# Moving the projections, copies and silus of a Mamba mixer within its iterations

## The chip, the cores and the metric

The kernel runs on one core of a Trainium2 chip. The metric is device time in microseconds. Engines are named as in the profile: PE (TensorE, matmuls), DVE (VectorE), ACT (ScalarE), POOL (GpSimd) and SP (which only issues DMAs here).

## The reference

All is float32. Four sequences of 2048 positions with 512 features go through a feed-forward block, a Mamba mixer and again the feed-forward block. Only the mixer is touched by the change:

```python
x_in = inp - mean(inp)                    # inp is the layernormed input, 4 x 2048 x 512
x, z = split(x_in @ W_in, 2)              # 1024 inner features each
x = silu(conv(x, 4 taps per feature) + conv_b)
Bm, Cm = split(x @ W_x, 2)                # 16 states each
delta = softplus(x @ W_dt + b_dt)
# for every feature d and state s, over time t:
h = exp(delta * A) * h + delta * Bm * x   # the scan
y = sum_s(h * Cm) + x * D
out = (y * silu(z)) @ W_out + inp
```

## The kernel before

The mixer (`mixer_phase`) works on chunks of 256 positions, 32 in all, 8 per sequence. Features lie on the partitions, in ND = 8 blocks `b` of 128. The 16 states of a block go in NG = 4 groups `g` of 4. So a chunk has NU = 32 iterations `n = 4 b + g`. In each iteration one group of one block is exponentiated, scanned and summed:

- POOL makes `mx_dbu` (L816) for four states, and multiplies the last two states of three iterations ago by C (L797). It may be up to four iterations ahead of the scan.
- ACT makes exp(delta A) for the four states, two at a time ("halves" 0 and 1), into one of three PSUM banks `mx_ps_da` (L944). Half h of iteration n is number p = 2 n + h, and its bank is p modulo 3. The bank of half 1 of iteration n was last that of half 0 of iteration n-1. It is free only when DVE has multiplied it by C (`mx_hc`, L1042) and ACT has copied the last column (`keep_psum`, L896). A second copy (`keep`, L878) saves the last column of the states that lie in SBUF; it waits for DVE's last scan of the iteration.
- DVE scans (L1030: two states of half 0, one of half 1, then `mx_hc`, then the other one of half 1).
- PE sums the states by products with an identity (L1177, L1186), three and four iterations behind.

`mx_hc` has four buffers, so DVE in iteration n waits until PE has done its sums of iteration n-1.

Beside this, each engine does parts of the next chunks at fixed iterations. They are written as lists of iterations relative to a chunk's start (`IN_AT`, `GATE_AT`, `DT_AT`, ...), negative ones lying in the chunks before, and `due` looks up what an iteration holds. For a block b: the input product of PE (`input_product`, L1126), the four taps of the convolution on DVE one iteration later (`conv`, L995 and L1002), the gate product (`gate_product`, L1134) and its copy to SBUF by ACT (`copy_z`, L845), and the delta product (`dt_product`, L1153), read by ACT two iterations later (`relu`, L863 and L864) and finished by `exp_neg` (L868), `log` (L872) and an addition on POOL (L788). These products go through two PSUM banks `mx_ps_m0` and `mx_ps_m1`. A third holds B and C and the output. Modulo 4, iterations hold:

| part | before |
|---|---|
| delta product (PE) | 0 |
| gate product (PE), copy of z (ACT) | 1, 2 |
| input product (PE), taps (DVE) | 3, 0 |
| skip and gating (DVE, L1008, L1016) | 1 |

Every eighth iteration (5 modulo 8) ACT loads another function table, runs silu over two blocks of z and two of u (L850, L838) and loads the first table again: "the table block" below. It stands at the iteration's end. Residual additions (L1021) are in iterations 9 and 20, output products (L1165) on PE in 2, 3, 6, 7, 11, 14, 15 and 18. The order on each engine is the order of the code, and semaphores do the rest. The loop body holds two chunks.

## Time and profile before

| what | us |
|---|---|
| median of 3 runs (lowest to highest) | 5637.62 (5636.91 to 5640.59) |
| the profiled execution, its own time | 5640.59 |
| its span in the profile | 5638.8 |
| PE busy | 5415.7 |
| DVE busy | 4953.1 |
| POOL busy | 4269.8 |
| ACT busy | 3483.3 |

The span runs from the first to the last instruction. Busy times are those in which an engine has an instruction at work; PE's ends are modelled, so its starts are the firmer numbers. "Waits" name the instruction that stood and the one that released it. The feed-forward phases lie before and behind the mixer and are the same in both kernels.

### The profile page before, as it was taken

Reading aid. Unit: us, or ns where it says so; the run is one execution under the profiler, and the core shown is the slowest. Engines: PE = TensorE matmul, PEld = TensorE weight load, DVE = VectorE, ACT = ScalarE, POOL = GpSimd, SP = SyncE. Lnnn points to the kernel's source line nnn. Section 1 sums busy time; section 2 is a strip of 40 time slices with the busy share of each in tenths; the row PEclk is TensorE's granted clock in tenths of the full one; section 3 lists DMA queues with packets and bytes.
Section 4 is the critical chain, followed back from the end, with each engine's and each line's share of the span. In section 5 each row is a group of like instructions: output and inputs, shape, how many; then the busy total and the mean of one; then the engine's idle time right before and its main releaser. Section 6 shows DMA issues by size and latency. Waiting matters only on the chain. (4 is left out here: it accounts for less than half of the span.)

```text
span 5638.8 us, 85025 instructions
## 1 busy us (share of the span) xinstructions
PE 5415.7 (96%) x23584; PEld 4381.7 (78%) x23584; DVE 4953.1 (88%) x8180; ACT 3483.3 (62%) x8814; POOL 4269.8 (76%) x2671
## 2 busy tenths in 40 slices
PE   7999889999999999999999999999999999979999
PEld 6777667877877778787878787877878787857887
DVE  6888669999999999999999999999999999966775
ACT  4444346766666667667667666766766676644443
POOL 2232249999999999999999999999999999931110
PEclk9999989999999999999999999999999999989999
DMA  2212131111111111111111111111111111121111
GB/s 83 90 67 89 60 118 38 42 42 43 50 49 61 46 43 42 42 42 43 42 47 42 43 42 50 57 53 47 42 43 42 43 42 43 46 94 53 56 56 45
DMA packets 140165, 298.66 MB, mean 53 GB/s; under 512 B 23425, under 2 KB 41889, under 8 KB 139681
## 3 DMA queue, kind: packets, MB, share of 16 engines
q1 hardware_dynamic: 139680, 293.09, 15.7%
q8 instruction: 196, 3.21, 0.2%
q14 instruction: 289, 2.36, 0.1%
HBM read 223.79 MB, written 69.27 MB: 52 GB/s over the span
## 5 line engine op out<-in xcount | busy, mean ns | idle before, releaser
L816 POOL TENSOR_TENSOR mx_dbu<-mx_bs,mx_du 128x1024 f32<-128x1024 f32 x1024 | 2415.1, 2359 | 41.4 <-POOL mx_du L809 32.8
L944 ACT ACTIVATE mx_ps_da<-mx_dl,mx_a 128x256 f32<-128x256 f32 x4096 | 1774.7, 464 | 72.4 <-DVE mx_hp L1030 37.9
L1030 DVE TENSOR_TENSOR_SCAN mx_hp<-mx_ps_da,mx_hst,mx_dbu 128x256 f32<-128x256 f32 x2048 | 1501.4, 733 | 0.3 <-ACT mx_ps_da L944 0.3
L1030 DVE TENSOR_TENSOR_SCAN mx_ps_da<-mx_ps_da,mx_hst,mx_dbu 128x256 f32<-128x256 f32 x2048 | 1417.7, 738 | 31.8 <-ACT mx_ps_da L944 18.5
L797 POOL TENSOR_TENSOR mx_hp<-mx_hp,mx_cs 128x512 f32<-128x512 f32 x1024 | 1303.8, 1273 | 4.9 <-ACT mx_hst L878 4.9
L1186 PE MATMUL mx_ps_y<-mx_hp,mx_ident 128*128 128x256 f32 x4096 | 1055.3, 380 | 0.0
L1177 PE MATMUL mx_ps_y<-mx_hc,mx_ident 128*128 128x256 f32 x4096 | 1051.4, 379 | 0.0
L1153 PE MATMUL mx_ps_m<-mx_u,mx_w_dt 128*128 128x256 f32 x4128 | 946.3, 383 | 36.7 <-issue 36.7
L1186 PEld LDWEIGHTS mx_ps_y<-mx_hp,mx_ident 128*128 128x128 f32 x4096 | 776.0, 190 | 173.7 <-issue 60.1
L1153 PEld LDWEIGHTS mx_ps_m<-mx_u,mx_w_dt 128*128 128x128 f32 x4128 | 792.3, 192 | 150.4 <-issue 42.2
L896 ACT ACTIVATE mx_hst<-mx_ps_da 128x2 f32<-128x2 f32 x1022 | 173.9, 170 | 1142.9 <-DVE mx_hc L1042 1124.8
L1177 PEld LDWEIGHTS mx_ps_y<-mx_hc,mx_ident 128*128 128x128 f32 x4096 | 779.5, 190 | 105.0
L1042 DVE TENSOR_TENSOR mx_hc<-mx_ps_da,mx_cs 128x512 f32<-128x512 f32 x1024 | 689.2, 673 | 147.4 <-PE mx_ps_y L1177 141.6
L1134 PE MATMUL mx_ps_m<-mx_hT,mx_w_in 128*128 128x256 f32 x2072 | 502.9, 385 | 46.5 <-DVE mx_u L1002 46.5
L1126 PE MATMUL mx_ps_m<-mx_hT,mx_w_in 128*128 128x259 f32 x2136 | 514.5, 383 | 3.8 <-DVE mx_w_in L987 2.6
L1126 PEld LDWEIGHTS mx_ps_m<-mx_hT,mx_w_in 128*128 128x128 f32 x2136 | 406.5, 191 | 121.8 <-issue 59.6
L201 POOL TENSOR_TENSOR f_rstd<-f_ve,f_half 128x4 f32<-128x4 f32 x48 | 48.5, 1011 | 597.8 <-DVE f_ve L330 597.4
L1134 PEld LDWEIGHTS mx_ps_m<-mx_hT,mx_w_in 128*128 128x128 f32 x2072 | 391.9, 192 | 123.6 <-DVE mx_u L1002 70.8
L1165 PE MATMUL mx_ps_m<-mx_w_out,mx_gy 128*128 128x512 f32 x1024 | 480.7, 592 | 0.8 <-DVE mx_xo L1021 0.8
L1002 DVE SCALAR_TENSOR_TENSOR mx_u<-mx_ps_m,mx_cw,mx_u 128x256 f32<-128x256 f32 x798 | 379.6, 476 | 18.3
L209 POOL TENSOR_TENSOR f_dsh<-f_xhT 128x2048 f32<-128x2048 f32 x32 | 117.4, 3669 | 355.4 <-ACT f_xhT L249 355.4
L788 POOL TENSOR_TENSOR mx_dl<-mx_dl,mx_en 128x256 f32<-128x256 f32 x257 | 186.8, 727 | 235.0 <-ACT mx_en L872 232.4
(93 smaller groups left out, 6833.4 us busy)
## 6 DMA issues: line engine op xcount, KB each, us to landing
mx_bs<-bc_scratch SPq DMA_DIRECT2D x132, 512.0 KB, 3.7
mx_cs<-bc_scratch SPq DMA_DIRECT2D x132, 512.0 KB, 4.2
mx_hT<-hT_scratch SPq DMA_DIRECT2D x34, 518.0 KB, 4.0
f_x<-in_L_attn_inp SPq DMA_DIRECT2D x16, 1024.0 KB, 5.2
xs_scratch<-f_x SPq DMA_DIRECT2D x16, 1024.0 KB, 4.4
hT_scratch<-f_h2T SPq DMA_DIRECT2D x16, 1024.0 KB, 5.5
mx_xo<-xs_scratch SPq DMA_DIRECT2D x32, 512.0 KB, 5.4
x_scratch<-mx_xo SPq DMA_DIRECT2D x32, 512.0 KB, 5.3
```

The lines of the kernel that those rows point to most:

```text
L797: G.tensor_tensor(h, h, cs[:, g, SD:SG, :], ALU.mult).then_inc(s_pr, 1)
L816: G.tensor_tensor(dbu[:, n % NM], bs[:, g], bcast(du[:, b % 2, :], SG), ALU.mult).then_inc(s_m1, 1)
L944: ins = A.activation(ps_da[DA_BANK[p]][:, k, :], dl[:, b % NL, :], ACT.Exp, scale=a_sb[:, b, s:s + 1])
L1002: V.scalar_tensor_tensor(out=q, in0=in_bank(b)[:, step:step + T], scalar=cw[:, step, b:b + 1], in1=q, op0=ALU.mult, op1=ALU.add).then_inc( ...
L1030: ins = V.tensor_tensor_scan(da if half == 0 else hp[:, n % NH, k, :], da, dbu[:, n % NM, s, :], hst[:, b, SG * g + s:SG * g + s + 1], ALU ...
L1042: V.tensor_tensor(hc[:, n % NC, :, :], ps_da[DA_BANK[2 * n]][:, :, :], cs[:, g, 0:SD, :], ALU.mult).then_inc(s_m2, 1)
L1126: ins = M.matmul(in_bank(b)[:, 0:TH], w_in_sb[:, f, b * P:(b + 1) * P], hT[:, cp, f, :], start=(f == 0), stop=(f == NB - 1))
L1134: ins = M.matmul(m_bank(b)[:, 0:T], w_in_sb[:, f, DI + b * P:DI + (b + 1) * P], hT[:, cp, f, PAD_L:PAD_L + T], start=(f == 0), stop=(f == ...
L1153: ins = M.matmul(m_bank(b)[:, 0:T], w_dt_sb[:, k, b * P:(b + 1) * P], u[:, cp, k, :], start=(k == 0), stop=(k == ND - 1))
L1165: ins = M.matmul(ps_c[:, :], gy[:, cp, b, j * P:(j + 1) * P], w_out_sb[:, b, :], start=(b == 0), stop=(b == ND - 1), skip_group_check=True)
L1177: ins = M.matmul(ps_y[b % 2][:, 0:T], ident[:, :], hc[:, n % NC, k, :], start=(g == 0 and k == 0), stop=False, skip_group_check=True)
L1186: ins = M.matmul(ps_y[b % 2][:, 0:T], ident[:, :], hp[:, n % NH, k, :], start=False, stop=(g == NG - 1 and k == SG - SD - 1), skip_group_c ...
```

## The change

The gate product moves two iterations earlier, to 3 modulo 4, and the input product two iterations earlier, to 1 modulo 4 (with the taps in 2 and the copy of z in 0 modulo 4). The input product now takes the same PSUM bank as the other products of its block, and so the order of use of a bank is gate, input, delta: the gate product waits for a `relu`, the input product for a copy of z, the delta product for the taps. The table block moves one iteration earlier, to 4 modulo 8, and does u before z. The state copy `keep` moves from behind the exponents of half 1 to ahead of them.

```diff
--- before.py
+++ after.py
@@ -628,12 +628,12 @@
         mean_w = hp[:, 0, 0, 0:P]
 
 
-        IN_AT = [NG * b - NU - 9 for b in range(ND)]
-        GATE_AT = [NG * b - 11 for b in range(ND)]
+        IN_AT = [NG * b - NU - 11 for b in range(ND)]
+        GATE_AT = [NG * b - 13 for b in range(ND)]
         BC_AT = [-10]
         DT_AT = [NG * b - 8 for b in range(ND)]
-        U_SILU_AT = [2 * NG * k - NU - 3 for k in range(ND // 2)]
-        Z_SILU_AT = [2 * NG * k - 3 for k in range(ND // 2)]
+        U_SILU_AT = [2 * NG * k - NU - 4 for k in range(ND // 2)]
+        Z_SILU_AT = [2 * NG * k - 4 for k in range(ND // 2)]
         YG_AT = [NG * b + NG + 5 for b in range(ND)]
         OUT_AT = [NU + 2, NU + 3, NU + 6, NU + 7, NU + 11, NU + 14, NU + 15, NU + 18]
         OUT_PARTS = len(OUT_AT) // TJ
@@ -663,9 +663,6 @@
 
         def m_bank(b):
             return ps_m[b % 2]
-
-        def in_bank(b):
-            return ps_m[(b + 1) % 2]
 
         ps_c = ps_m[2]
 
@@ -937,6 +934,11 @@
                             bank_scanned(i, p)
                         else:
                             keep_psum(i, p)
+                        if half == 1:
+                            if n >= KEEP_LAG:
+                                keep(i, n - KEEP_LAG)
+                            elif not is0(i):
+                                keep(i - 1, NU + n - KEEP_LAG)
                         if before(p) % 2 == 0:
                             psum_kept(i, p)
                         for k in range(SD):
@@ -946,10 +948,6 @@
                         if half == 0:
                             for bb, s in due(DT_AT, n, i, RELU):
                                 relu(i + s, bb)
-                    if n >= KEEP_LAG:
-                        keep(i, n - KEEP_LAG)
-                    elif not is0(i):
-                        keep(i - 1, NU + n - KEEP_LAG)
                     for bb, s in due(GATE_AT, n, i, ZCOPY):
                         copy_z(i + s, (par + s) % 2, bb)
                     for bb, s in due(BC_AT, n, i, COPY):
@@ -960,10 +958,10 @@
                         log(i + s, bb)
                     if due(U_SILU_AT, n, i):
                         A.preload_act_table_set("silu_and_others")
+                        for k, s in due(U_SILU_AT, n, i):
+                            silu_u(i + s, (par + s) % 2, k)
                         for k, s in due(Z_SILU_AT, n, i):
                             silu_z(i + s, (par + s) % 2, k)
-                        for k, s in due(U_SILU_AT, n, i):
-                            silu_u(i + s, (par + s) % 2, k)
                         A.preload_act_table_set("natural_log_exp_and_others")
 
             def epilogue():
@@ -992,14 +990,14 @@
                 q = u[:, cp, b, :]
                 if step == 0:
                     dve.wait_ge(s_pi, ND * c + (b + 1))
-                    V.tensor_scalar(q, in_bank(b)[:, 0:T], cw[:, 0, b:b + 1], cb[:, b:b + 1],
+                    V.tensor_scalar(q, m_bank(b)[:, 0:T], cw[:, 0, b:b + 1], cb[:, b:b + 1],
                                     ALU.mult, ALU.add).then_inc(s_c0, 1)
                     return
                 if step == 1:
                     dve.wait_ge(s_c0, ND * c + (b + 1))
                 else:
                     dve.wait_ge(s_cv, (KC - 2) * ND * c + ((KC - 2) * b + step - 1))
-                V.scalar_tensor_tensor(out=q, in0=in_bank(b)[:, step:step + T], scalar=cw[:, step, b:b + 1],
+                V.scalar_tensor_tensor(out=q, in0=m_bank(b)[:, step:step + T], scalar=cw[:, step, b:b + 1],
                                        in1=q, op0=ALU.mult, op1=ALU.add).then_inc(s_cq if step == KC - 1 else s_cv, 1)
 
             def with_skip(c, cp, b):
@@ -1113,23 +1111,26 @@
 
             def input_product(c, cp, b):
 
-                if is0(c) and b < 2:
+                if not is0(c):
+                    pe.wait_ge(s_zc, ND * (c - 1) + (b + 1))
+                elif b >= 2:
+                    pe.wait_ge(s_cq, b - 1)
+                else:
                     pe.wait_ge(s_cen, 2 * DI // 512)
-                elif is0(c):
-                    pe.wait_ge(s_cq, b - 1)
-                elif not (isinstance(c, int) and c == 1 and b == 0):
-                    pe.wait_ge(s_rl, ND * (c - 1) + b)
                 if b == 0:
 
                     pe.wait_ge(s_ht[cp], 8 * (c - cp) + 16)
                 for f in range(NB):
-                    ins = M.matmul(in_bank(b)[:, 0:TH], w_in_sb[:, f, b * P:(b + 1) * P], hT[:, cp, f, :],
+                    ins = M.matmul(m_bank(b)[:, 0:TH], w_in_sb[:, f, b * P:(b + 1) * P], hT[:, cp, f, :],
                                    start=(f == 0), stop=(f == NB - 1))
                 ins.then_inc(s_pi, 1)
 
             def gate_product(c, cp, b):
 
-                pe.wait_ge(s_cq, ND * (c + 1) + b)
+                if is0(c) and b < 2:
+                    pe.wait_ge(s_cq, ND - 1 + b)
+                else:
+                    pe.wait_ge(s_rl, ND * c + (b - 1))
                 for f in range(NB):
                     ins = M.matmul(m_bank(b)[:, 0:T], w_in_sb[:, f, DI + b * P:DI + (b + 1) * P], hT[:, cp, f, PAD_L:PAD_L + T],
                                    start=(f == 0), stop=(f == NB - 1))
@@ -1147,7 +1148,7 @@
 
             def dt_product(c, cp, b):
 
-                pe.wait_ge(s_zc, ND * c + (b + 1))
+                pe.wait_ge(s_cq, ND * (c + 1) + (b + 1))
                 pe.wait_ge(s_u, ND * (c + 1))
                 for k in range(ND):
                     ins = M.matmul(m_bank(b)[:, 0:T], w_dt_sb[:, k, b * P:(b + 1) * P], u[:, cp, k, :],
```

Line numbers on the engines shift by two or three: L944 is L946 in the changed kernel, L878 is L875, L1030 is L1028.

On ACT, around the first table block of a chunk (iteration 4 or 5; `mx_ps_da` with its bank number). Before:

```order
L944 ACTIVATE mx_ps_da1<-mx_dl,mx_a 128x256 x2
L896 ACTIVATE mx_hst<-mx_ps_da2 128x2
L944 ACTIVATE mx_ps_da2<-mx_dl,mx_a 128x256 x2
L878 ACTIVATE mx_hst<-mx_hp 128x2
L962 ACT_TABLE_LOAD
L850 ACTIVATE mx_gy<-mx_gy 128x512
L838 ACTIVATE mx_u<-mx_u 128x512
L967 ACT_TABLE_LOAD
L944 ACTIVATE mx_ps_da0<-mx_dl,mx_a 128x256 x2
```

After:

```order
L946 ACTIVATE mx_ps_da2<-mx_dl,mx_a 128x256 x2
L893 ACTIVATE mx_hst<-mx_ps_da0 128x2
L875 ACTIVATE mx_hst<-mx_hp 128x2
L946 ACTIVATE mx_ps_da0<-mx_dl,mx_a 128x256 x2
L842 ACTIVATE mx_gy<-mx_ps_m0 128x256
L960 ACT_TABLE_LOAD
L835 ACTIVATE mx_u<-mx_u 128x512
L847 ACTIVATE mx_gy<-mx_gy 128x512
L965 ACT_TABLE_LOAD
L946 ACTIVATE mx_ps_da1<-mx_dl,mx_a 128x256 x2
```

The block is one iteration earlier. The copy of z (L842) stands right ahead of it, and the state copy L875 ahead of the exponents into bank 0 instead of behind those into bank 2.

On DVE, from the `mx_hc` that ACT needed last before that block to the scan that needs the exponents behind it. Before (iteration 4 to the start of 6):

```order
L1042 TENSOR_TENSOR mx_hc<-mx_ps_da2,mx_cs 128x512
L995 TENSOR_SCALAR mx_u<-mx_ps_m0,mx_cw,mx_cb 128x256
L1030 SCALAR_TENSOR_TENSOR mx_hp<-mx_ps_da0,mx_hst,mx_dbu 128x256
L1002 SCALAR_TENSOR_TENSOR mx_u<-mx_ps_m0,mx_cw,mx_u 128x256 x3
L1030 SCALAR_TENSOR_TENSOR mx_ps_da1<-mx_ps_da1,mx_hst,mx_dbu 128x256 x2
L1030 SCALAR_TENSOR_TENSOR mx_hp<-mx_ps_da2,mx_hst,mx_dbu 128x256
L1042 TENSOR_TENSOR mx_hc<-mx_ps_da1,mx_cs 128x512
L1030 SCALAR_TENSOR_TENSOR mx_hp<-mx_ps_da2,mx_hst,mx_dbu 128x256
L1008 SCALAR_TENSOR_TENSOR mx_ps_y1<-mx_u,mx_d,mx_ps_y1 128x256
L1016 TENSOR_TENSOR mx_gy<-mx_ps_y1,mx_gy 128x256
L1030 SCALAR_TENSOR_TENSOR mx_ps_da0<-mx_ps_da0,mx_hst,mx_dbu 128x256 x2
```

After (iteration 3 to the start of 5):

```order
L1040 TENSOR_TENSOR mx_hc<-mx_ps_da0,mx_cs 128x512
L1028 SCALAR_TENSOR_TENSOR mx_hp<-mx_ps_da1,mx_hst,mx_dbu 128x256
L1028 SCALAR_TENSOR_TENSOR mx_ps_da2<-mx_ps_da2,mx_hst,mx_dbu 128x256 x2
L1028 SCALAR_TENSOR_TENSOR mx_hp<-mx_ps_da0,mx_hst,mx_dbu 128x256
L1040 TENSOR_TENSOR mx_hc<-mx_ps_da2,mx_cs 128x512
L1028 SCALAR_TENSOR_TENSOR mx_hp<-mx_ps_da0,mx_hst,mx_dbu 128x256
L1028 SCALAR_TENSOR_TENSOR mx_ps_da1<-mx_ps_da1,mx_hst,mx_dbu 128x256 x2
```

The taps, the skip and the gating no longer lie in this stretch.

On PE, iterations 0 to 3 of a chunk. Before:

```order
L1153 MATMUL mx_ps_m0<-mx_u,mx_w_dt 128x256 x8
L1186 MATMUL mx_ps_y1<-mx_hp,mx_ident 128x256 x2
L1177 MATMUL mx_ps_y1<-mx_hc,mx_ident 128x256 x2
L1134 MATMUL mx_ps_m1<-mx_hT,mx_w_in 128x256 x4
L1186 MATMUL mx_ps_y1<-mx_hp,mx_ident 128x256 x2
L1177 MATMUL mx_ps_y1<-mx_hc,mx_ident 128x256 x2
L1165 MATMUL mx_ps_m2<-mx_w_out,mx_gy 128x512 x2
L1186 MATMUL mx_ps_y1<-mx_hp,mx_ident 128x256 x2
L1177 MATMUL mx_ps_y1<-mx_hc,mx_ident 128x256 x2
L1165 MATMUL mx_ps_m2<-mx_w_out,mx_gy 128x512 x2
L1126 MATMUL mx_ps_m0<-mx_hT,mx_w_in 128x259 x4
```

After:

```order
L1154 MATMUL mx_ps_m0<-mx_u,mx_w_dt 128x256 x8
L1187 MATMUL mx_ps_y1<-mx_hp,mx_ident 128x256 x2
L1178 MATMUL mx_ps_y1<-mx_hc,mx_ident 128x256 x2
L1124 MATMUL mx_ps_m1<-mx_hT,mx_w_in 128x259 x4
L1187 MATMUL mx_ps_y1<-mx_hp,mx_ident 128x256 x2
L1178 MATMUL mx_ps_y1<-mx_hc,mx_ident 128x256 x2
L1166 MATMUL mx_ps_m2<-mx_w_out,mx_gy 128x512 x2
L1187 MATMUL mx_ps_y1<-mx_hp,mx_ident 128x256 x2
L1178 MATMUL mx_ps_y1<-mx_hc,mx_ident 128x256 x2
L1166 MATMUL mx_ps_m2<-mx_w_out,mx_gy 128x512 x2
L1135 MATMUL mx_ps_m0<-mx_hT,mx_w_in 128x256 x4
```

Gate product (L1134, now L1135) and input product (L1126, now L1124) have changed places, with the bank that each writes.

## Rows read from the trace of the kernel before

**Rows 1.** The page of the kernel before, part 1: busy us, share of the span, instructions.

```profile
PE 5415.7 (96%) x23584; PEld 4381.7 (78%) x23584; DVE 4953.1 (88%) x8180; ACT 3483.3 (62%) x8814; POOL 4269.8 (76%) x2671
```

**Rows 2.** Instructions that write `mx_dbu` (times min/median/max in ns, first and last start).

```profile
L816 POOL TENSOR_TENSOR mx_dbu<-mx_bs,mx_du x1024: 2339/2358/2400, 775.8 to 4975.6; 128x1024 f32<-128x1024 f32 x171
```

**Rows 3.** Busy time in three chunks: stretch, its length, engines, granted clock, DMA share, GB/s.

```profile
2479.80:2609.90 130.10, 128.72 (x562) 104.83 (x561) 124.46 (x211) 91.03 (x250) 124.90 (x81) 1.00 0.14 45
2609.90:2742.00 132.10, 128.95 (x562) 104.71 (x561) 124.51 (x211) 91.04 (x250) 124.95 (x80) 1.00 0.14 45
1555.00:1691.10 136.10, 130.53 (x561) 105.97 (x561) 124.51 (x211) 91.12 (x250) 124.96 (x81) 0.99 0.14 45
```

**Rows 4.** Waits: engine, tile, line, releaser: us in total, times, longest.

```profile
ACT mx_hst L896 <- DVE mx_hc L1042: 1124.8, 775, 3.1
...
DVE mx_hc L1042 <- PE mx_ps_y L1177: 141.6, 136, 2.2
...
PEld mx_ps_m L1134 <- DVE mx_u L1002: 70.8, 64, 5.1
...
PEld mx_ps_m L1153 <- issue: 42.2, 15, 3.9
```

**Rows 5.** Timeline of PE: start, us, engine, line, operation, tiles, count, [idle before].

```profile
2490.28 1.99 PE L1134 MATMUL mx_ps_m<-mx_hT,mx_w_in 128*128 128x256 f32 x8 [1.38 <-DVE mx_u L1002]
```

**Rows 6.** Timeline of DVE around a table block (iterations 4 to 6).

```profile
2502.75 0.69 DVE L1042 TENSOR_TENSOR mx_hc<-mx_ps_da,mx_cs 128x512 f32<-128x512 f32 x1
2503.36 0.54 DVE L995 TENSOR_SCALAR mx_u<-mx_ps_m,mx_cw,mx_cb 128x256 f32<-128x256 f32 x1
...
2504.47 1.50 DVE L1002 SCALAR_TENSOR_TENSOR mx_u<-mx_ps_m,mx_cw,mx_u 128x256 f32<-128x256 f32 x3
...
2509.19 0.46 DVE L1008 SCALAR_TENSOR_TENSOR mx_ps_y<-mx_u,mx_d,mx_ps_y 128x256 f32<-128x256 f32 x1
...
2510.11 1.40 DVE L1030 TENSOR_TENSOR_SCAN mx_ps_da<-mx_ps_da,mx_hst,mx_dbu 128x256 f32<-128x256 f32 x2
```

**Rows 7.** Timeline of ACT, the same table block.

```profile
2504.80 1.28 ACT L962 ACT_TABLE_LOAD   x1
...
2507.26 1.28 ACT L967 ACT_TABLE_LOAD   x1
2508.56 0.87 ACT L944 ACTIVATE mx_ps_da<-mx_dl,mx_a 128x256 f32<-128x256 f32 x2
```

**Rows 8.** Timeline of DVE and ACT in a plain iteration.

```profile
2512.06 0.67 DVE L1042 TENSOR_TENSOR mx_hc<-mx_ps_da,mx_cs 128x512 f32<-128x512 f32 x1
...
2512.64 0.74 DVE L1030 TENSOR_TENSOR_SCAN mx_hp<-mx_ps_da,mx_hst,mx_dbu 128x256 f32<-128x256 f32 x1
2512.76 0.17 ACT L896 ACTIVATE mx_hst<-mx_ps_da 128x2 f32<-128x2 f32 x1
...
2512.97 0.88 ACT L944 ACTIVATE mx_ps_da<-mx_dl,mx_a 128x256 f32<-128x256 f32 x2
2513.30 1.38 DVE L1030 TENSOR_TENSOR_SCAN mx_ps_da<-mx_ps_da,mx_hst,mx_dbu 128x256 f32<-128x256 f32 x2
...
2513.78 0.19 ACT L878 ACTIVATE mx_hst<-mx_hp 128x2 f32<-128x2 f32 x1
2513.87 0.40 ACT L872 ACTIVATE mx_en<-mx_en 128x256 f32<-128x256 f32 x1
...
2514.58 0.72 DVE L1030 TENSOR_TENSOR_SCAN mx_hp<-mx_ps_da,mx_hst,mx_dbu 128x256 f32<-128x256 f32 x1
...
2515.23 0.67 DVE L1042 TENSOR_TENSOR mx_hc<-mx_ps_da,mx_cs 128x512 f32<-128x512 f32 x1
```

**Rows 9.** Timeline of DVE, the residual addition.

```profile
2526.84 0.69 DVE L1021 TENSOR_TENSOR mx_xo<-mx_ps_m,mx_xo 128x512 f32<-128x512 f32 x1
```

**Rows 10.** Timeline of DVE at the jump back of the loop.

```profile
2617.22 0.76 DVE L1030 TENSOR_TENSOR_SCAN mx_ps_da<-mx_ps_da,mx_hst,mx_dbu 128x256 f32<-128x256 f32 x1 [1.93 <-ACT mx_hst L878]
```

**Rows 11.** Busy time in 20 us after another jump back.

```profile
3660.00:3680.00 20.00, 16.51 (x63) 13.58 (x62) 16.59 (x29) 11.70 (x36) 19.47 (x13) 0.83 0.55 180
```

## The prediction

> **What bounds the kernel now.** I read the busy shares first [rows 1]. Over the whole span TensorE is at 96%, and DVE and POOL, idle in the feed-forward phases, are lower. The change touches only the mixer, which the one `mx_dbu` product per iteration delimits: 1024 of them start between 775.8 and 4975.6 us [rows 2]. So 1023 iterations take 4199.8 us, 4.105 us each, and a chunk of 32 takes 131.4 us. I then cut out two neighbouring chunks, from one first `mx_dbu` to the next [rows 3]. The reader is to see three engines close together: in the 130.1 us of the odd chunk PE is busy 128.7, POOL 124.9 and DVE 124.5, ACT only 91.0. The even chunk takes 132.1 us with the same work. Chunks alternate because the loop body holds two.
>
> PE has the least room. What it waits for in the mixer are two things [rows 4]: the gate product for the convolution on DVE (70.8 us in 64 waits, two a chunk) and "issue" at L1153, 42.2 us in 15, which is the jump back of the loop. DVE waits for PE 141.6 us in 136, always at `mx_hc`, about 4.4 us a chunk. ACT has its largest wait at the state copy L896 (1124.8 us): it is held by the three exponent banks, not by its own work. That wait is the place to look at, because it says that ACT's free time cannot be moved ahead at will.
>
> **PE: the gate product's wait.** Now the input product takes the buffer on which the gate product of the next block follows two iterations later, with the taps between. In the trace the gate product waits 1.38 us for the last tap, once more in each chunk [rows 5]. After the change a gate product waits for a `relu` early in the iteration before, and the input product, two iterations later, for the copy of z on ACT. That copy depends on DVE's `mx_hc` of one iteration earlier and nothing later than its last scan. So PE may run about 3 us further ahead of DVE. Worth at most the 70.8 us. The matmuls are the same in number and shape. Where PE has 128.7 of 130.1 us, taking the wait away can only help if nothing else takes longer than PE.
>
> **ACT: the table block moves into a short stretch.** A bank of exponents is reused after three halves, so ACT can prepare the second half of iteration n only when DVE has finished `mx_hc` of n-1, and it cannot go beyond. Every eighth iteration it then swaps tables, runs two silus and swaps back. I measure everything from the start of the last `mx_hc` that ACT needed.
>
> Before [rows 6, 7]: that `mx_hc` starts at 2502.75 (iteration 4). The block runs from 2504.80, and the exponents for iteration 6 run from 2508.56 to 2509.43, 6.68 us after. DVE wants them at 2510.11, 7.36 us after. It is covered with 0.68 us to spare, because DVE has in this stretch the four taps (0.54 and 1.50 us long) and the skip and gating (0.92 us, from 2509.19 to 2510.11).
>
> After, the block is one iteration earlier, in n = 4, 12, 20, 28, the taps are in n = 2 modulo 4 and the skip still in n = 1 modulo 4. So from `mx_hc` of iteration 3 DVE has only its last scan and one plain iteration before it wants the exponents of iteration 5. From the plain stretch [rows 8]: scan at +0.58, next iteration at +1.24, and a plain iteration is 15.23 - 12.06 = 3.17 us. DVE is there at +4.41.
>
> ACT in the same measure, from [rows 7, 8]: L896 starts at +0.70. The state copy L878 now stands ahead of the second exponents, and it needs DVE's last scan, over at +1.32. So it starts at +1.35. Exponents follow 0.10 later (as 13.78 to 13.87 after a copy), at +1.45, and the next ACT instruction stands 0.81 behind their start (12.97 to 13.78), +2.26. This is the copy of z, 0.36 us, to +2.62. Block start to first exponent is 2508.56 - 2504.80 = 3.76, so +6.40; two exponents take 0.87, over at +7.27. DVE waits from 4.41 to 7.3: 2.9 us. In iteration 20 the residual addition, whose iteration stays, lies in this stretch; it is 0.69 us long [rows 9], less the overlap of some 0.1 us that its neighbours show: 2.3 us there. A chunk: 3 x 2.9 + 2.3 = 11.0 us.
>
> In the other iterations the moved state copy costs nothing: the second exponents end at +2.33 and DVE wants them at 1.24 + 1.28 = +2.52. The order u before z is nothing either, both inputs are long there. The copy of z moves from n = 2 to n = 0 modulo 4 and is paid above. POOL's order doesn't change; it can be four iterations ahead and has 124.9 us of work.
>
> The Trainium skill speaks against this change more strongly: "ScalarE: Activation LUTs", What ACT_TABLE_LOAD costs, puts about 1.38 us of drain on top of each 1.28 us load. By an estimate from that page the block would be 2 x 2.66 + 1.24 = 6.6 us and each stall 2.8 us longer, some 360 us more in 128 blocks. The rows show 1.28 us for a load and 0.02 us to its neighbour, so I keep 3.76.
>
> **The sum.** DVE has 124.5 us of work a chunk [rows 3]. It stands 130.1 - 124.5 = 5.6 us, 4.4 of them for PE; of the 1.2 us of small gaps that are left I keep half, some 0.5 us. Its wait for PE goes, as PE with 128.7 us now has over 7 us of room. DVE is then alone on the path: 124.5 + 0.5 + 11.0 = 136.0 us. At the jump back DVE stood 1.93 us [rows 10]; with DVE on the path it stays, 15 times (as many as PE's waits for "issue" [rows 4]) by 2.0 us. Mixer: 32 x 136.0 + 30 = 4382 us, against 32 x 131.4 = 4203 (rounded up from the 1024 iterations). The first chunk has less skip and output work, take off 3: +176 us. The prologue holds the same products; I estimate it at 0, within 2 us either way (one tap sequence of some 2 us is all that the two products could gain or lose against one another). The profiled execution took 5640.6 us, its span 5638.8: 5640.6 + 176 = 5817. It was the slowest of three, 3.0 us above the median of 5637.6, and I take 5815.
>
> Bounds: if the moved copy costs no time the second exponents end as early as now (13.85 - 12.06 = +1.79 instead of 2.33), a stall is 2.35 and the chunk has 8.8 instead of 11.0: 70 us less, 5745. If ACT also waits for PE's gate product before the copy of z: I take its lateness from the 1.38 us of now [rows 5], in the two blocks of four where an output part goes ahead of it in the same iteration of PE, 2 x 1.38 x 32 = 88 us more, 5903. I see PE ahead there, so I stay near the middle.
>
> **Rivals.** (1) *Faster: PE was the bound and is freed.* For it: PE's 128.7 of 130.1 us, and 64 waits that disappear. It decides if the table block stays under cover, that is if ACT reached it 2.9 us earlier than I make it. Against: three banks and L896's wait. It would give 5637.6 - 70.8, about 5567. (2) *The waits add up.* The 11.0 us come on top while DVE's 4.4 us for PE stays (heavy groups of iterations keep PE late): 32 x 4.4 = 141 more, 5956. Against: a chunk 6 us longer lets PE catch up. (3) *PE's clock.* Shortly after a jump back the granted clock is 0.83 over 20 us in which PE is busy 16.5 [rows 11], a mixture of 1.2 and 2.4 GHz. PE will stand idle 136.0 - 128.7 = 7.3 us a chunk instead of 1.4. If that brought the mean grant to 0.90, 128.7 / 0.90 = 143 us a chunk and PE would bound again, 7 us above mine: about 6040. It decides below a mean of 128.7 / 136.0 = 0.95; one chunk at 0.99 took 136.1 us [rows 3], so dips do cost. The Trainium skill has this as "TensorE: Matmul & The Clock Gate", HAM oscillation: bursts with waits between them run at the low level again and again. The rows show the dip at the loop only, not at waits of 1.4 us. (4) *The stall is covered in part*, by waits that DVE would have had in the same place: 5660 to 5740.
>
> **Chances.** Forecast 0.75 (5745 to 5885); rival 4 0.08; rivals 2 and 3 together 0.10; rival 1 0.04; nothing to be seen 0.03. A measurement of this kernel can tell 0.2%, 11 us, from no change. Faster 0.04, same 0.03, slower 0.93. The range for 8 in 10 is 5735 to 5890: both bounds, a little of rival 4.
>
> **What would show it.** In the changed profile DVE's scan of the first half should wait for ACT's exponents (L1028 for L946) some 128 times, 2.9 us each in three of four, 350 us in all; the wait of `mx_hc` for PE should be nearly gone, and the wait of the gate product for `mx_u` with it. Chunks should take 136 and 138 us, DVE's busy 124.5 in each. The exponents should start 3.76 us after the table load, behind a copy of z. I am wrong if the stall is under 2 us, if DVE still waits over 100 us for PE, or if the chunk is shorter than 130 us.

## The result: 3.3% slower, and the profile after

The changed kernel takes 5827.31 us (median of 4, 5820.42 to 5832.01) against 5638.68 us (4 runs, 5636.91 to 5640.59). The ratio is 1.0334, 95% interval 1.0316 to 1.0351. The forecast was 5815 us.

The page after, part 1, which answers to [rows 1]:

```profile
PE 5458.8 (94%) x23592; PEld 4383.5 (75%) x23592; DVE 4946.0 (85%) x8184; ACT 3452.6 (59%) x8814; POOL 4272.3 (73%) x2671
```

DVE's work is the same (4946 against 4953 us), its share is down to 85%: the waits grew, not the work. PE is busy 43 us longer for the same matmuls, in part because its clock was low for longer (see "The jump" below). The start and end of the mixer [rows 2], and a pair of chunks cut as in [rows 3] (stretch, length, busy time of PE, PEld, DVE, ACT, POOL, granted clock, DMA share, GB/s):

```profile
L813 POOL TENSOR_TENSOR mx_dbu<-mx_bs,mx_du x1024: 2339/2358/2391, 772.8 to 5163.5; 128x1024 f32<-128x1024 f32 x171
```

```profile
3108.40:3244.40 136.00, 129.53 (x562) 104.37 (x561) 123.98 (x211) 90.03 (x250) 124.96 (x80) 1.00 0.14 44
3244.40:3383.60 139.20, 132.10 (x562) 106.28 (x561) 124.25 (x211) 90.18 (x251) 125.00 (x81) 0.98 0.14 43
```

1023 iterations took 5163.5 - 772.8 = 4390.7 us, 190.9 more than before. The whole loss lies in the mixer: the span of the profiled execution grew by 186.8 us, as the mixer also starts 3.0 us earlier. An odd chunk takes 136.0 us instead of 130.1, with PE and DVE both idle for longer. The waits (engine, tile, line, releaser: us in total, times, longest), against [rows 4]:

```profile
ACT mx_hst L875 <- DVE mx_hp L1028: 632.0, 884, 3.2
...
DVE mx_ps_da L1028 <- ACT mx_ps_da L946: 363.1, 146, 3.0
...
PEld mx_ps_m L1154 <- DVE mx_u L1000: 211.1, 112, 4.3
...
PEld mx_ps_m L1135 <- ACT mx_dl L861: 49.5, 35, 1.5
```

```profile
L1040 DVE TENSOR_TENSOR mx_hc<-mx_ps_da,mx_cs 128x512 f32<-128x512 f32 x1024 | 683.1, 667 | 6.9 <-PE mx_ps_y L1178 6.9
```

The reader is to see a wait of 363.1 us of DVE for ACT's exponents (18.5 us before), 6.9 us left of DVE's 141.6 us for PE at `mx_hc` (the last line, a group of instructions with the idle time before it at its end), and that PE's wait for the taps has not gone but moved: from the gate product (70.8 us) to the delta product (211.1 us). The gate product now waits 49.5 us for the `relu` (L861) instead. One table block, timeline of DVE and ACT in iterations 3 to 5, the counterpart of [rows 6 to 8]:

```profile
2581.82 0.67 DVE L1040 TENSOR_TENSOR mx_hc<-mx_ps_da,mx_cs 128x512 f32<-128x512 f32 x1
...
2583.17 0.21 ACT L875 ACTIVATE mx_hst<-mx_hp 128x2 f32<-128x2 f32 x1 [0.48 <-DVE mx_hp L1028]
2583.28 0.86 ACT L946 ACTIVATE mx_ps_da<-mx_dl,mx_a 128x256 f32<-128x256 f32 x2
...
2584.08 0.36 ACT L842 ACTIVATE mx_gy<-mx_ps_m 128x256 f32<-128x256 f32 x1
...
2584.46 1.28 ACT L960 ACT_TABLE_LOAD   x1
...
2588.22 0.87 ACT L946 ACTIVATE mx_ps_da<-mx_dl,mx_a 128x256 f32<-128x256 f32 x2
...
2589.13 0.76 DVE L1028 TENSOR_TENSOR_SCAN mx_ps_da<-mx_ps_da,mx_hst,mx_dbu 128x256 f32<-128x256 f32 x1 [2.82 <-ACT mx_ps_da L946]
```

`mx_hc` starts at 2581.82. The state copy L875 starts 1.35 us later, the exponents at +1.46, the copy of z L842 at +2.26, the block at +2.64, the next exponents at +6.40 and are over at +7.27; DVE scans at +7.31, after standing 2.82 us. Such an idle time is counted from the end of the instruction before, which lies some 0.1 us behind the start that its neighbour would have had.

### The profile page after: what moved, and what is told of

It reads as the page before. It is cut to its first block and busy times, and to the rows that moved or that the text cites. A ratio compares the mean times of both kernels' runs of the same rounds, so it can differ in the third digit from the quotient of the medians.

```text
span 5825.6 us, 85064 instructions
## 1 busy us (share of the span) xinstructions
PE 5458.8 (94%) x23592; PEld 4383.5 (75%) x23592; DVE 4946.0 (85%) x8184; ACT 3452.6 (59%) x8814; POOL 4272.3 (73%) x2671
## 5 line engine op out<-in xcount | busy, mean ns | idle before, releaser
L946 ACT ACTIVATE mx_ps_da<-mx_dl,mx_a 128x256 f32<-128x256 f32 x4096 | 1746.1, 461 | 3.5
L1028 DVE TENSOR_TENSOR_SCAN mx_ps_da<-mx_ps_da,mx_hst,mx_dbu 128x256 f32<-128x256 f32 x2048 | 1421.6, 740 | 373.6 <-ACT mx_ps_da L946 363.1
L1028 DVE TENSOR_TENSOR_SCAN mx_hp<-mx_ps_da,mx_hst,mx_dbu 128x256 f32<-128x256 f32 x2048 | 1503.8, 734 | 0.0
L1154 PE MATMUL mx_ps_m<-mx_u,mx_w_dt 128*128 128x256 f32 x4128 | 988.3, 394 | 184.8 <-DVE mx_u L1000 167.0
L1154 PEld LDWEIGHTS mx_ps_m<-mx_u,mx_w_dt 128*128 128x128 f32 x4128 | 804.3, 197 | 344.8 <-DVE mx_u L1000 211.1
L875 ACT ACTIVATE mx_hst<-mx_hp 128x2 f32<-128x2 f32 x1024 | 208.2, 203 | 632.0 <-DVE mx_hp L1028 632.0
L1135 PE MATMUL mx_ps_m<-mx_hT,mx_w_in 128*128 128x256 f32 x2080 | 495.5, 380 | 35.6 <-ACT mx_dl L861 35.4
L1124 PE MATMUL mx_ps_m<-mx_hT,mx_w_in 128*128 128x259 f32 x2136 | 514.3, 383 | 4.9 <-DVE mx_w_in L985 2.6
L1135 PEld LDWEIGHTS mx_ps_m<-mx_hT,mx_w_in 128*128 128x128 f32 x2080 | 390.8, 189 | 156.9 <-issue 59.7
L1124 PEld LDWEIGHTS mx_ps_m<-mx_hT,mx_w_in 128*128 128x128 f32 x2136 | 405.9, 190 | 70.5 <-DVE mx_w_in L985 3.4
```

What stands on the lines that cost most here:

```text
L946: ins = A.activation(ps_da[DA_BANK[p]][:, k, :], dl[:, b % NL, :], ACT.Exp, scale=a_sb[:, b, s:s + 1])
L1028: ins = V.tensor_tensor_scan(da if half == 0 else hp[:, n % NH, k, :], da, dbu[:, n % NM, s, :], hst[:, b, SG * g + s:SG * g + s + 1], ALU ...
L1124: ins = M.matmul(m_bank(b)[:, 0:TH], w_in_sb[:, f, b * P:(b + 1) * P], hT[:, cp, f, :], start=(f == 0), stop=(f == NB - 1))
L1135: ins = M.matmul(m_bank(b)[:, 0:T], w_in_sb[:, f, DI + b * P:DI + (b + 1) * P], hT[:, cp, f, PAD_L:PAD_L + T], start=(f == 0), stop=(f == ...
L1154: ins = M.matmul(m_bank(b)[:, 0:T], w_dt_sb[:, k, b * P:(b + 1) * P], u[:, cp, k, :], start=(k == 0), stop=(k == ND - 1))
```

## The experiments

Each is timed against the kernel before on the same chip; the medians of that were 5636.95, 5633.82 and 5635.16 us in the three sessions. Where two kernels of different sessions are compared, the difference of their ratios and that of their medians differ by some 2 to 7 us; both are given where it matters.

**The block back in its old place.**

```diff
-        U_SILU_AT = [2 * NG * k - NU - 4 for k in range(ND // 2)]
-        Z_SILU_AT = [2 * NG * k - 4 for k in range(ND // 2)]
+        U_SILU_AT = [2 * NG * k - NU - 3 for k in range(ND // 2)]
+        Z_SILU_AT = [2 * NG * k - 3 for k in range(ND // 2)]
```

> The changed kernel with one thing undone: the table block is back in iterations 5, 13, 21 and 29, one iteration later than in the changed kernel. The products, the copy of z and the early state copy stay as changed. Theory A (the loss is the time by which the table block outlasts DVE's work since the mx_hc that ACT needed): from mx_hc of iteration 4 DVE has its last scan (1.24 us), a plain iteration (3.17) and skip and gating (0.92), 5.33 us; ACT has no copy of z ahead of the block and reaches the first exponents at 2.35 + 3.76, done at 6.98. Stall 1.65 us four times a chunk, 6.6 instead of 10.7 measured: 4.1 x 32 = 131 us less than the changed kernel, about 5696. Theory B (the loss comes from the products' new places, PE's wait for the taps at the delta product, which is new, or POOL's wait for the logarithm): the block's place is no matter, about 5827. Theory C (the moved products freed PE and the block is all that hides it): under 5640.

Measured 5732.79 us (ratio 1.0171, 1.0156 to 1.0187): 94.5 us less than the changed kernel by the medians, 92 by the ratios. The block's place matters, and it takes half of the loss with it, but it saved 37 us less than theory A said. The timeline of this kernel behind a block shows why:

```profile
2515.37 0.46 ACT L860 ACTIVATE mx_en<-mx_ps_m,mx_bdt 128x256 f32<-128x256 f32 x1
2515.47 1.40 DVE L1028 TENSOR_TENSOR_SCAN mx_ps_da<-mx_ps_da,mx_hst,mx_dbu 128x256 f32<-128x256 f32 x2 [1.61 <-ACT mx_ps_da L946]
2515.73 0.46 ACT L861 ACTIVATE mx_dl<-mx_ps_m,mx_bdt 128x256 f32<-128x256 f32 x1
...
2516.14 0.21 ACT L875 ACTIVATE mx_hst<-mx_hp 128x2 f32<-128x2 f32 x1
...
2516.28 0.87 ACT L946 ACTIVATE mx_ps_da<-mx_dl,mx_a 128x256 f32<-128x256 f32 x2
...
2517.19 0.75 DVE L1028 TENSOR_TENSOR_SCAN mx_hp<-mx_ps_da,mx_hst,mx_dbu 128x256 f32<-128x256 f32 x1 [0.32 <-ACT mx_ps_da L946]
```

The first stall is 1.61 us, where 1.65 was expected. 1.7 us later DVE stands once more, 0.32 us, for the exponents of the second half. Behind a block in 5 modulo 8 comes iteration 6, in which the two reads of the delta product (L860, L861) lie between the two halves. ACT is late already and does not catch up before them. 4 x 0.33 x 32 = 42 us is about what was missing. An odd chunk took 132.8 us, 3.2 less than in the changed kernel, where theory A had 4.1. In the changed kernel a plain iteration follows the block, and there is no second stall: the four waits of an odd chunk for ACT are all at the first half.

**The state copy back behind the exponents.**

```diff
-                        if half == 1:
-                            if n >= KEEP_LAG:
-                                keep(i, n - KEEP_LAG)
-                            elif not is0(i):
-                                keep(i - 1, NU + n - KEEP_LAG)
...
+                    if n >= KEEP_LAG:
+                        keep(i, n - KEEP_LAG)
+                    elif not is0(i):
+                        keep(i - 1, NU + n - KEEP_LAG)
                     for bb, s in due(GATE_AT, n, i, ZCOPY):
```

> The changed kernel with the state copy (L875) back behind the exponents of the second half; block and products as changed. Theory A: the exponents ahead of the block no longer wait for DVE's last scan and end 0.54 us earlier (1.79 instead of 2.33 after mx_hc), so each of the four stalls is 0.54 us shorter: 2.2 us a chunk, 69 us in all, about 5758. Rival A2 (the copy only fills a gap in which ACT would wait anyway, and the block starts when it did): no change, 5827.

Measured 5773.58 us (1.0241, 1.0225 to 1.0257), 54 us less than the changed kernel by the medians, 52 by the ratios: the early copy costs, as theory A says. Stalls in the middle of a chunk are 2.37 us instead of 2.82, so 0.45 us shorter each and not 0.54: 4 x 0.45 x 32 = 58 us.

```profile
DVE mx_ps_da L1027 <- ACT mx_ps_da L941: 302.2, 138, 2.5
```

DVE's wait falls by 363.1 - 302.2 = 61 us, near the 69 expected.

**Both back**: only the products and the copy of z are moved (both diffs above).

> The changed kernel with table block and state copy both back in their old places: only the products and the copy of z are moved. Theory A: after mx_hc of iteration 4 the block starts at about 1.93 and the exponents end at 6.56, DVE is there at 5.33: 1.23 us stall four times a chunk. DVE: 125.2 + 4.9 = 130.1 us a chunk against 136.0, so 189 us less than the changed kernel: about 5638, the same as the kernel before, with another cause: stalls of DVE for ACT (some 150 us in all) where the kernel before had stalls of DVE for PE (141.6 us). Theory B (the products' new places cost time by themselves): well over 5700. Theory C (the products' move is a gain once the block is back): PE's 128.7 us a chunk, 45 to 70 us under the kernel before, about 5580.

Measured 5675.62 us (1.0072, 1.0058 to 1.0085), 152 us less than the changed kernel and 38 more than expected. The wait of DVE for the exponents, 137.6 us at the first half, is near the 150 named; the second stall of 0.33 us is here too (40.3 us in 126):

```profile
DVE mx_ps_da L1027 <- ACT mx_ps_da L941: 137.6, 129, 3.1
...
DVE mx_hp L1027 <- ACT mx_ps_da L941: 40.3, 126, 0.3
```

An odd chunk took 131.1 us, 1.0 more than expected. The second stalls, 4 x 0.33 = 1.3 us, were not in theory A. So the moved products alone are a small loss, even with the block where it was. The reason by the order is that the taps have left the stretch over which the block lies. By themselves, with the block small, they are no loss, as the next pair shows.

**Without table loads, changed kernel and kernel before.** In both, a copy stands in place of each silu and the loads in the loop are left out, so both compute something else.

```diff
                     if due(U_SILU_AT, n, i):
-                        A.preload_act_table_set("silu_and_others")
...
-                        A.preload_act_table_set("natural_log_exp_and_others")
...
-                A.activation(q, q, ACT.Silu).then_inc(s_u, 2)
+                A.activation(q, q, ACT.Copy).then_inc(s_u, 2)
```

> The changed kernel without the table loads of the block in the chunks (2 x 1.28 us in each of 128), and with a copy in place of each silu, so that it computes something else; all else as changed. The block shrinks from 3.76 to about 1.2 us. Theory A: exponents are ready at 2.64 + 1.2 + 0.87 = 4.7 us, DVE is there at 4.4: 0.3 us stall four times a chunk, DVE 126.4. PE with 128.7 us becomes the bound: 7.2 us less a chunk, about 5600. If DVE's stalls have another source than the block (theory B): 5800 or more.

> The kernel before without the table loads of the block and with a copy in place of each silu, so that it computes something else: the counterpart of e4_no_table_loads. Theory A: in the kernel before the block lay under DVE's taps, skip and gating with 0.68 us to spare and cost nothing; PE waits for the taps at the gate product as before. Odd chunks stay at 130.1 us, the whole within 0.2% of 5637. Against the 5624 of the changed kernel without loads this leaves 13 us as the worth of the products' move by itself, with PE's wait at the gate product (70.8 us) gone in odd chunks (129.05 us measured) and given back at the loop's jump. Rival: the block delayed relu and copy of z, and so PE, also in the kernel before: then 5600 or less.

Measured 5624.31 us (0.9976, 0.9966 to 0.9985) for the changed kernel and 5642.78 us (1.0015, 1.0006 to 1.0025) for the one before. The changed kernel gains 203 us by it; the kernel before gains nothing and is even 0.15% slower (why is open), so there the block was covered. One odd and one even chunk of each, changed kernel first:

```profile
2997.00:3126.00 129.00, 128.47 (x561) 104.73 (x561) 124.13 (x211) 79.17 (x241) 124.94 (x80) 1.00 0.14 46
3126.00:3259.50 133.50, 130.08 (x562) 105.92 (x561) 124.33 (x211) 79.29 (x241) 124.97 (x80) 0.99 0.14 45
```

```profile
3005.70:3135.80 130.10, 128.73 (x562) 104.66 (x561) 124.47 (x211) 80.77 (x242) 124.90 (x81) 1.00 0.14 46
3135.80:3268.10 132.30, 128.89 (x562) 104.55 (x561) 124.52 (x211) 80.80 (x242) 124.95 (x80) 1.00 0.14 45
```

With the block small the moved products are worth 130.1 - 129.0 = 1.1 us in an odd chunk, and give about half of it back at the jumps: chunks 3 to 30 together take 65 us more than 28 times an odd chunk, against 50 in the kernel before without loads. Theory A had put the changed kernel at 5600. The odd chunks are what it said, bound by PE, but it kept the jumps as they were in the changed kernel, where this sum is 44 us. Between the two kernels lie 5642.8 - 5624.3 = 18 us by the medians, 22 by the ratios. That is what the change was able to win, and 203 us is what the loads and silus of the block took.

**The early copy alone, on the kernel before** (the diff of the second experiment the other way round).

> The kernel before with one part of the change: the state copy stands ahead of the exponents of the second half. Theory A (the copy costs only what the cover lacks): DVE's last scan of iteration 4 ends 1.80 us after mx_hc starts (a tap lies before it), the copy and then the exponents end at 2.80, the block's first exponents are complete at 2.82 + 3.76 + 0.87 = 7.45, DVE wants them at 7.36: 0.1 us short, 0.4 us a chunk, partly under DVE's waits for PE. So 0 to 13 us above the kernel before, where the same move in the changed kernel costs 54 us (5827 against 5774). Rival (the early copy costs ACT and DVE the same everywhere): 54 us more, about 5690.

Measured 5697.12 us (1.0102, 1.0086 to 1.0117): 62 us. Theory A's 0 to 13 fell, and the rival's number was near, though not its reason. Behind a block:

```profile
2134.79 1.40 DVE L1031 TENSOR_TENSOR_SCAN mx_ps_da<-mx_ps_da,mx_hst,mx_dbu 128x256 f32<-128x256 f32 x2
...
2135.05 0.46 ACT L864 ACTIVATE mx_dl<-mx_ps_m,mx_bdt 128x256 f32<-128x256 f32 x1
...
2136.52 0.75 DVE L1031 TENSOR_TENSOR_SCAN mx_hp<-mx_ps_da,mx_hst,mx_dbu 128x256 f32<-128x256 f32 x1 [0.33 <-ACT mx_ps_da L949]
```

DVE scans at 2134.79, 0.12 us later than it could (the gating starts at 2134.32 and the next instruction follows it by 0.35): the first shortfall is as small as I said. A second one follows, 0.33 us at 2136.52, again behind the reads of the delta product. I had reckoned only up to the first scan. But the stalls alone do not make 62 us. Two odd chunks, 9 and 11:

```profile
1967.63:2098.45 130.82, 128.75 (x562) 104.70 (x561) 125.16 (x211) 89.83 (x251) 125.02 (x81) 1.00 0.14 45
2234.89:2367.39 132.50, 130.42 (x562) 105.86 (x561) 125.16 (x211) 89.83 (x250) 124.94 (x81) 0.99 0.14 44
```

In chunk 9 the waits of DVE for exponents are 1.3 us, and its waits for PE at `mx_hc` 2.7 us, where an odd chunk before had 4.2. So the stalls take the place of waits, and the chunk is only 0.7 us longer than the 130.1 of before. Chunk 11 has the same stalls and is 1.7 us longer again. What differs is PE's clock:

```profile
2245.64 2.96 PE L1135 MATMUL mx_ps_m<-mx_hT,mx_w_in 128*128 128x256 f32 x8 [2.08 <-DVE mx_u L1003]
...
2259.80 0.69 DVE L1043 TENSOR_TENSOR mx_hc<-mx_ps_da,mx_cs 128x512 f32<-128x512 f32 x1 [1.81 <-PE mx_ps_y L1178]
```

```profile
2246.00:2251.00 5.00, 5.00 (x17) 4.10 (x16) 4.90 (x10) 3.09 (x10) 4.92 (x4) 0.66 0.28 108
```

PE has stood 2.08 us for the taps (1.38 in the kernel before [rows 5]), and then the granted clock is 0.66 over 5 us, a mixture of 1.2 and 2.4 GHz. The gate product takes 2.96 us, where it took 2.00 in chunk 9, behind a wait of 2.06 us. At `mx_hc` of 2259.80 DVE then stands 1.81 us for PE. Of the 14 odd chunks from 3 to 29, eleven have such a fall of the clock and take 132.5 us or a little more, three have none and take 130.8. By these numbers the stalls cost 32 x 0.7 = 22 us and the clock 32 x 11/14 x 1.7 = 43 us (estimates). That is the cost which rival 3 of the prediction named, on another kernel. What makes the clock fall behind a wait in one chunk and not in another is not shown.

**The order turned by two iterations.** Gate, input and delta product in the changed order, but with the taps again at 0 modulo 4, under which the old block lies.

```diff
-        IN_AT = [NG * b - NU - 11 for b in range(ND)]
-        GATE_AT = [NG * b - 13 for b in range(ND)]
-        BC_AT = [-10]
-        DT_AT = [NG * b - 8 for b in range(ND)]
+        IN_AT = [NG * b - NU - 9 for b in range(ND)]
+        GATE_AT = [NG * b - 11 for b in range(ND)]
+        BC_AT = [-8]
+        DT_AT = [NG * b - 6 for b in range(ND)]
...
-        OUT_AT = [NU + 2, NU + 3, NU + 6, NU + 7, NU + 11, NU + 14, NU + 15, NU + 18]
+        OUT_AT = [NU + 3, NU + 4, NU + 7, NU + 8, NU + 11, NU + 15, NU + 16, NU + 19]
...
-        EVAC_AT = [NU + 9, NU + 20]
+        EVAC_AT = [NU + 10, NU + 21]
...
-        RELU, EXP, LOG, ADD = 2, 2, 3, 4
+        RELU, EXP, LOG, ADD = 2, 2, 4, 5
```

(on the kernel with both back.)

> A version that keeps the changed kernel's order of use of the banks (gate, input, delta) but turns it by two iterations against DVE's other work: taps in 0 modulo 4 again, gate product in 1, input product in 3, delta product in 2 modulo 4, B/C product in 24, output products out of its way (3, 4, 7, 8, 11, 15, 16, 19), residuals in 10 and 21, logarithm and addition one iteration later, block and state copy where the kernel before has them. Theory A: the block is covered by taps, skip and gating as in the kernel before (no stall of DVE for ACT), and PE no longer waits for the taps: PE-bound odd chunks of 129.0 us as in e4_no_table_loads. If the loop's jump costs what it did there (even chunks 133.5), about 5624; if it costs what it does in the kernel before (132 to 133), about 5605. Theory B (the products' places are a loss by themselves): over 5650.

Measured 5607.34 us (0.9953, 0.9940 to 0.9967), faster than the kernel before. Odd chunks took 128.3 to 128.6 us, but for chunk 1 (129.5) and for chunks 15 and 23 (135.1 and 135.4), into which a part of the cost of the next jump falls. PE's wait for the taps is down to 32.5 us in 31 waits. The reads of the delta product now lie in 0 modulo 4, and the second stall is gone: in odd chunk 17 DVE waits twice, both times for PE.

**Four chunks in the loop body**, on the kernel before, on the turned one and on the changed one:

```diff
-            body(0, 0)
-            body(1, 1)
-            with eng.Fori(1, MC // 2) as c2:
-                for par in range(2):
-                    body(2 * c2 + par, par)
+            for k in range(4):
+                body(k, k % 2)
+            with eng.Fori(1, MC // 4) as c4:
+                for k in range(4):
+                    body(4 * c4 + k, k % 2)
...
-                with eng.Fori(0, MC // 2) as c2:
-                    for par in range(2):
-                        body(MC * b + 2 * c2 + par, par)
+                with eng.Fori(0, MC // 4) as c4:
+                    for k in range(4):
+                        body(MC * b + 4 * c4 + k, k % 2)
```

> The kernel before with a loop body of four chunks instead of two, nothing else: some 5 jumps back instead of 15. Measures what a jump costs: even chunks took on average 133.3 us against 130.1. If that is the jump, 10 fewer save 10 x 3.2 = 32 us, about 5605. If it is not the jump (fetching straight code stalls as well), 5637.

> e6_shifted with the loop body of four chunks. Theory: PE-bound chunks of 129.0 us and few jumps, so the two gains add: 32 x 1.05 = 34 us and 10 jumps of about 4.4 us, about 5570 to 5580. If the gain at PE was only an earlier arrival at the jump, it comes back here in full; if PE's lead is spent elsewhere, no more than e7_before_four gives.

> The changed kernel with the loop body of four chunks. In it the chunks behind a jump took 139.0 us on average against 136.0, 3.0 us more, where I had 2.0. If that is the jump: 10 fewer save 30 us, about 5797. If it is something else in every second chunk (PE's clock, which fell to the low level 21 times in the changed kernel's mixer, 9 times before), little changes: 5820.

Measured 5616.24 us (0.9970, 0.9959 to 0.9981), 5576.35 us (0.9897, 0.9882 to 0.9912) and 5810.68 us (1.0317, 1.0303 to 1.0331). The saving is 18 us on the kernel before, 31 us on the turned one and 17 us on the changed one (10 by the ratios, 1.0334 - 1.0317), where 32, 44 (10 jumps of 4.4) and 30 were expected. The turned one came out in its range of 5570 to 5580 all the same, which its terms do not give: 5634 - 34 - 44 = 5556.

Ten jumps were too many. From chunk 4 on, 14 chunks are dear with two chunks in the loop body and six with four (8, 12, 16, 20, 24 and 28 in the kernel before, each behind a jump or a loop's entry), so eight went. A jump that is left costs what it did: in the kernel before the six take 133.4 us on average and the 14 took 133.4. Eight times 3.3 is 26 us, and the mixer of the profiled execution is 24.4 us shorter than before. By the medians it is 18, as the profiled execution of the kernel before took 5640.6 us, 7 above the 5633.8 with which this version is compared.

In the changed kernel with four the six dear chunks are 1.7 us above the others on average, but from chunk 9 on these take 136.6 to 137.1 us instead of 136.0, and that takes back about half of what the jumps gave. It is not PE's clock: chunks 9, 10, 25 and 26, with a granted clock of 1.00, take 136.7 us like their neighbours. DVE stands two more times in each of chunks 9 and 10, by 0.2 to 0.3 us. I have not found out why. In the turned one with four, a chunk away from the jump:

```profile
2064.40:2192.70 128.30, 128.30 (x561) 104.80 (x560) 124.14 (x211) 90.90 (x249) 125.13 (x80) 1.00 0.14 46
```

PE is busy in all of its 128.3 us. This is the fastest version, 57 us or 1.0% below the kernel before, and it is bound by PE's own work.

## Why the prediction was right, point by point

- *The stall.* Forecast 2.9 us, and 2.3 us with the residual addition; measured 2.82 and 2.24. Every station of ACT's chain came at its time within 0.02 us, to the end of the exponents at +7.27. (The block starts at +2.64, where I had the copy of z end at +2.62; 2.62 + 3.76 is 6.38 and not the 6.40 that I wrote and that came.) Because the chain is made of starts read from neighbouring instructions, not of durations, overlaps of 0.1 us were in it. The same overlap is why 7.31 - 4.41 = 2.90 us by the starts is 2.82 as an idle time.
- *The sum of a chunk.* Forecast 136.0 us, measured 136.0. DVE's busy time fell a little, to 124.0 from 124.5, and the four stalls of the chunk (three of 2.8 us and one of 2.2) are 10.7 us of the 12 that are left. So 1.3 us are small gaps, where I kept 0.5: work and stalls came out 0.8 us too high and the gaps 0.8 too low, and that they cancel is luck.
- *DVE's wait for PE goes*: from 141.6 to 6.9 us. Rival 2, that waits add up, fell for this kernel. With the early copy on the kernel before DVE still waited 123.5 us for PE: there the stalls, 1.3 us in an odd chunk, took the place of only as much of the waits (4.2 down to 2.7 us), and where PE's clock fell the waits were 4.5 us.
- *The gate product's wait for the taps goes*: yes, but I said nothing of where PE would wait instead. It waits for the taps at the delta product, 211.1 us, and for the `relu` at the gate product, 49.5 us. In an odd chunk that is PE's surplus of time and costs nothing; the number alone would suggest the opposite.
- *The jump.* This was sized too small. The 14 even chunks from chunk 4 on took 138.3 us on average, 2.3 more than 136.0 (16 and 24, with 133.1 and 133.6, are among them; without these two it is 139.1, the 139.0 of the expectation on the changed kernel with four chunks). Chunks 15 and 23, the ones ahead, gave a further 11 us: 43 us in all, where I had 15 x 2.0 = 30. So the mixer grew by 191 us and not by 176. The mixer's start, which I had put at 0 within 2 us, came 3.0 us earlier and took some of it back: 5827 instead of 5815. Rival 3 has a small share: all that DVE waited for PE at `mx_hc` is 6.9 us. At a jump in the changed kernel, timeline of PE and DVE, and the granted clock (last but two in a row of busy times):

```profile
2702.05 5.38 PE L1154 MATMUL mx_ps_m<-mx_u,mx_w_dt 128*128 128x256 f32 x16 [3.94 <-DVE mx_u L1000]
...
2706.01 1.40 DVE L1028 TENSOR_TENSOR_SCAN mx_ps_da<-mx_ps_da,mx_hst,mx_dbu 128x256 f32<-128x256 f32 x2 [1.76 <-ACT mx_hst L875]
```

```profile
2698.00:2702.00 4.00, 0.11 (x1) 0.00 (x0) 3.93 (x8) 1.31 (x4) 1.64 (x3) 1.00 0.77 250
2702.00:2707.00 5.00, 4.95 (x15) 4.11 (x16) 3.24 (x6) 2.78 (x10) 5.00 (x3) 0.66 0.38 124
```

  PE has stood 3.94 us for the taps, and then the granted clock is 0.66 over 5 us, so for a good part of them it was at 1.2 instead of 2.4 GHz. The delta product takes 5.38 us; at 1.00 it takes 3.62 (at 2502.47 in the kernel before). The Trainium skill's "TensorE: Matmul & The Clock Gate", HAM oscillation, says that waits between bursts bring the engine back to its low clock; the trace agrees at this place. Inside the odd chunks it agrees in some and not in others. Chunks 5 and 9:

```profile
1456.12:1592.14 136.02, 129.57 (x562) 104.41 (x561) 124.01 (x211) 90.05 (x250) 124.98 (x80) 1.00 0.14 43
2008.00:2144.04 136.04, 130.66 (x562) 105.70 (x561) 124.03 (x211) 90.07 (x250) 124.98 (x81) 0.99 0.13 43
```

  In both PE stands 3.0 us for the taps near the chunk's start. In chunk 5 the clock stays at 1.00; in chunk 9 it falls, PE is busy 1.1 us longer, and the chunk takes the same 136.0 us. So here a single fall of the clock cost nothing, as DVE bounds the chunk (odd chunk 13, with two falls, took 137.2), and the mean of the span fell from 0.986 to 0.982 only: far from the 0.95 from which rival 3 would have decided.
- *The state copy costs nothing elsewhere*: true of the changed kernel, where it costs 54 us (5827 against 5774; I had put the bound at 70), and the waits of an odd chunk differ only at the four blocks. The order u before z, also put at nothing, was not run alone; the turned version keeps it and is faster than the kernel before.
- *The table load.* The block is 3.76 us from its load to the next exponents, in the changed kernel as before (2584.46 to 2588.22). The estimate from "ScalarE: Activation LUTs" (the Trainium skill), with a drain for each load, would have given 360 us more; ACT's next instruction starts 0.02 us behind the load.

The faster outcome (rival 1) needed a covered block. Without loads it comes, as far as 18 us, not the 70.8 us of the waits: PE's free time at a wait was partly spent again at the jump (65 us against 50).

## What to carry to other kernels

When an engine with much idle time does a long indivisible piece, look for what its successor has to do between the last release of a shared buffer and its own need; that stretch, not the idle share, is the cover. Here ACT was idle for 38% of the span (30% of a chunk) and the covered time was 7.36 us in one iteration and 4.41 us in its neighbour. Follow the piece through the second use behind it as well: a late engine that goes on to other work misses the next date too. And a wait that a reordering removes can be had without losing the cover, by turning the whole order instead of the one part.

## What I had not expected

- Stalls of 1.3 us a chunk on the kernel before cost 62 us in 5635, as PE's clock now fell in most odd chunks as well, where PE's wait for the taps was 2.1 us instead of 1.4. In an odd chunk PE, DVE and POOL are all busy for 95% or more of the 130.1 us, and the 1.7 us that PE lost by such a fall were lost to the chunk. In the changed kernel, where DVE bounds the chunk, a single such fall cost nothing.
- I expected 32 us from ten jumps fewer, and 18 came from eight. The kernel before has 14 dear even chunks of 132.0 to 136.1 us; with four chunks in the body it has six, of 132.2 to 135.1 us, 2 to 5 above the 130.1 of the others.
- PE's clock fell to the low level in 21 spells of the changed kernel's mixer, 102 us in all, against 10 spells and 41 us in the kernel before, while its busy share of the span fell only from 96 to 94% and the mean granted clock from 0.986 to 0.982. With the early copy on the kernel before it was 25 spells and 102 us, and there it set the time.
